# A convolution mixer with an expert layer: the last pair's pointwise product, the routing products and the coefficient products change places

## The chip, the core and the metric

The kernel runs on one core of one Trainium2 chip. The metric is device time in microseconds (us), the median over runs of one launch. Engines are named PE (TensorE), DVE (VectorE), ACT (ScalarE), POOL (GpSimd) and SP (SyncE). Each of them works through its own list of instructions in order, and semaphores order one list against another. SP, ACT and POOL also issue DMA transfers; a transfer that such an engine issues stands in that engine's list like any other instruction.

## The reference, cut to what matters

Sixteen images of 128 channels and 16 x 16 pixels go through a mixer and then through eight gated experts, top 2. The change lies in the mixer, where routing weights turn into filter coefficients:

```python
r = relu(conv1x1(relu(conv1x1(x, rw_fc1))), rw_conv); r = conv1x1(r, rw_fc2)
routeing = softmax(r.mean(axis=(2, 3)).reshape(Bn, NF, MED), axis=1)          # NF = 4, MED = 256
s = conv3x3(relu(conv3x3(x, sp_fc1)), sp_fc2)
spatial_routeing = softmax(s.mean(axis=(2, 3)).reshape(Bn, NF, MED), axis=1)
xp = star_scale * square(relu(einsum(x, w_pw1))) + star_bias
xf = rfft2(xp)
weight = einsum('bfc,hwf->bhwc', routeing, complex_weights)
spatial_weight = einsum('bfc,hwf->bhwc', spatial_routeing, spatial_weights)
out = einsum(xp * spatial_weight + irfft2(xf * weight), w_pw2)
```

So for each of 512 (image, filter) columns a softmax over four filters is taken, and its result is multiplied with two tables of coefficients, one of the Fourier filter and one of the spatial filter.

## The kernel before, in words

Images are handled in 8 pairs. **Phase A** (helper `phase_a`, once in each engine's list) goes over the pairs: normalise, transpose, pointwise product (`star_matmul`, L880 to 888: two products into banks `ps_pw`), 3 x 3 convolution (L903 to 907), two 1 x 1 products, and the Fourier transform (`forward`, L890 to 894). The last two pairs are deferred: the pointwise product of pair 7 and the transforms of pairs 6 and 7 come later.

**The stretch between the phases** is where the change lies. PE works out the coefficients of the Fourier filter (L924 to 931, "coefficient products", into bank `ps_x[0]`), then the routing logits (L934 to 950, "routing products", for which `r_cat` must have come from DVE), then pair 7's pointwise product (L951), then `forward` of pair 6, and then it waits for `coef` and for the first rows of `RS`. DVE forms the tap sums (L1219 to 1237), the low parts of the coefficients (L1239 to 1243), then the softmax: logits (L1247), maximum over four (L1251), difference (L1253), sum over four (L1256), reciprocal (L1258), product (L1260), and the low part of the result (L1263); behind these come the copies of pair 6's spectrum (L1187) and the scale of pair 7 (`star_scale`, L1181). ACT copies the high parts of the coefficients (L744 to 746), takes the exponential (L750) and pair 7's ReLU (`star_relu`, L714), copies the high part of the routing weights (L753), issues four transfers of routing weights to DRAM (L757) and squares pair 7 (L720).

SP's list in this stretch: wait for the high and low coefficient parts (L452 to 454); eight small transfers `coef_hl` to `coef` (L456, L458); `turn_spectrum` of pairs 0 and 1, which is two transfers of 256 KB each (L464); wait for the routing weights (L473, L474); four transfers of 64 KB to DRAM (L477), beside the four that ACT issues; wait for all eight; two transfers back from DRAM into `RS` (L484). POOL's list: constants (L609 to 614), then the fold of pair 7 (`fold_rows`, L573 and L574), then an index table (L618).

**Phase B** (`phase_b`) goes over the pairs again: `filters` (L971) multiplies `coef` with `RS`, DVE and POOL form products with the spectra, PE transforms back and projects, and the tokens are ranked and sent to their experts by indirect transfers that POOL issues (L646). The expert layer follows in steps of two tiles (L1118, L1095, L1102), with its results scattered by POOL (L676).

Every float32 operand of a filter product is kept as a high and a low part, which stand in separate rows of `coef` and of `RS`.

Of the kernel before, what the change touches and what calls it, by code (L numbers as in the profile page):

```python
# [18 lines left out]
ALU = mybir.AluOpType  # L19
ACT = mybir.ActivationFunctionType  # L20
AX = mybir.AxisListType
F32 = mybir.dt.float32
# [152 lines left out]
def flat(ap):  # L175
    return ap.rearrange("p a n -> p (a n)")


def metaformer(nc, io):
    with ExitStack() as ctx:  # L180
        def sb(name, shape, dt=F32):
            return ctx.enter_context(nc.sbuf_tensor(name, shape, dt))
# [16 lines left out]
        route_b = sb("route_b", [P, NF * P])  # L199
# [42 lines left out]
        tap_k = sb("tap_k", [P, 5, QUART])  # L242
        rw_k = sb("rw_k", [P, QUART])
        lg = sb("lg", [P, NF, P])
        lmax = sb("lmax", [P, P])
        lsum = sb("lsum", [P, P])
        r_hl = sb("r_hl", [P, 2, NF, P], F32R)
# [29 lines left out]
        def area(tensor, first_col):  # L277
# [73 lines left out]
            "ident_in consts_in tab_in x_in0 x_in1 x_in2 x_in3 route_in w1_in w3_in w2_in w_hi w_lo pad_zero coef_zero mhalf_set coef_ps "  # L351
            "coef_hi coef_lo coef_in a_stats a_aggr a_eps a_rstd a_norm a_tr a_xc a_xp a_pw a_conv a_rw1 a_relu_s "
            "a_relu_r a_rw2 a_rsum a_rows a_relu a_sq a_star a_fold a_dft a_spec r_cols r_full r_taps r_mm "
            "r_log r_max r_sub r_exp r_sum r_rec r_norm r_hi r_lo r_out0 r_out1 r_rows0 r_rows1 b_w b_sw b_p b_cross b_u b_ud b_y "
# [64 lines left out]
        def routing_cols(s, c):  # L419
            at = (2 * s + c) * QUART  # L420
            return r_hl[at:at + BATCH].rearrange("n h f m -> n (h f) m").bitcast(F32)

        CONSTS = 16 * 8
        block = ctx.enter_context(nc.Block())

# [2 lines left out]
        def _(sp):  # L428
# [22 lines left out]

            sp.wait_ge(S["coef_zero"], 1)  # L452
            sp.wait_ge(S["coef_hi"], 2)
            sp.wait_ge(S["coef_lo"], 2)
            for r in range(4):
                sp.dma_start(coef[4 * r:4 * r + 4, 0:4, :].bitcast(F32), coef_hl[:, r // 2, 0:4 * P].rearrange(  # L456
                    "f (c k) -> f c k", c=4).bitcast(F32)).then_inc(S["coef_in"], 16)
                sp.dma_start(coef[16 + 4 * r:20 + 4 * r, 4:6, :].bitcast(F32), coef_hl[:, r // 2, 4 * P:4 * P + PIX].rearrange(  # L458
                    "f (c k) -> f c k", c=2).bitcast(F32)).then_inc(S["coef_in"], 16)
# [95 lines left out]
        def _(pool):  # L555
# [57 lines left out]
            for b in range(BUFS):  # L613
                pool.memset(q_power[:, b::BUFS], float(E ** b)).then_inc(S["q_iota"], 1)

            fold_rows(PAIRS - 1, 1)

            pool.iota(XR[:, :, :, DIM], [[4 * P, PAIRS], [1, 4]], base=0, channel_multiplier=4,  # L618
# [68 lines left out]
        def _(act):  # L687
# [53 lines left out]
            act.wait_ge(S["consts_in"], CONSTS)  # L741
            pair_loop(act, phase_a)

            act.wait_ge(S["coef_ps"], 1)  # L744
            act.activation(coef_hl[:, 0, 0:4 * P], ps_x[0][0:NF, :], ACT.Copy).then_inc(S["coef_hi"], 1)
            act.activation(coef_hl[:, 0, 4 * P:4 * P + PIX], sw_rows[:, :], ACT.Copy).then_inc(S["coef_hi"], 1)

            act.wait_ge(S["r_sub"], 1)
            lg_flat = flat(lg[:])
            act.activation(lg_flat, lg_flat, ACT.Exp).then_inc(S["r_exp"], 1)  # L750
            star_relu(PAIRS - 1)
            act.wait_ge(S["r_norm"], 1)
            act.activation(flat(r_hl[:, 0]), lg_flat, ACT.Copy).then_inc(S["r_hi"], 1)  # L753
            act.wait_ge(S["r_lo"], 1)
# [115 lines left out]
        def _(pe):  # L870
# [50 lines left out]
            pe.wait_ge(S["consts_in"], CONSTS)  # L921
            pair_loop(pe, phase_a)

            pe.wait_ge(S["tab_in"], 16 * 9)  # L924
            pe.wait_ge(S["a_spec"], 2 * (PAIRS - 2))
            n = 0
            for part in range(2):
                for cw, table in ((cw_a, sel), (cw_b, sel_b)):
                    mm = pe.matmul(ps_x[0][0:NF, :], cw[:, :, part], table[:, part, :], start=(n == 0), stop=(n == 3))
                    n += 1  # L930
            mm.then_inc(S["coef_ps"], 1)


            pe.wait_ge(S["route_in"], 64)  # L934
            pe.wait_ge(S["w_zero"], 2)
            pe.wait_ge(S["r_cat"], 6)
# [11 lines left out]
                        routing_product(0, c, rw_k[:, :], rw2[:, :], True, True)  # L948
                    mm = routing_product(1, c, tap_k[:, t, :], sp2[:, t], t == 0, t == 4)
            mm.then_inc(S["r_mm"], 1)  # L950
            star_matmul(PAIRS - 1, 1)  # L951
            pe.wait_ge(S["coef_lo"], 2)
            forward(PAIRS - 2, 0)
            pe.wait_ge(S["coef_in"], 16 * 8)
            pe.wait_ge(S["r_rows0"], 16)
            pe.wait_ge(S["a_relu"], 2 * PAIRS)

# [203 lines left out]
        def _(dve):  # L1161
# [71 lines left out]
            for g in range(2):  # L1233
# [2 lines left out]
                dve.tensor_copy(tap_k[HALF:P, 0:4, cols], taps[half, 1:TAPS:2, :]).then_inc(S["r_cat"], 1)  # L1236
                dve.tensor_copy(rw_k[half, cols], rsum[half, :]).then_inc(S["r_cat"], 1)

            dve.wait_ge(S["coef_hi"], 2)  # L1239
# [5 lines left out]
            dve.wait_ge(S["tab_in"], 16 * 9)  # L1245
            dve.wait_ge(S["r_mm"], 1)
            dve.scalar_tensor_tensor(out=flat(lg[:]), in0=ps_logit[:, :], scalar=1.0 / PIX, in1=route_b[:, :],  # L1247
                                     op0=ALU.mult, op1=ALU.add).then_inc(S["r_log"], 1)
            lg_f = lg[:].rearrange("p f m -> p m f")
            dve.wait_ge(S["r_log"], 1)  # L1250
            dve.tensor_reduce(lmax[:, :], lg_f, AX.X, ALU.max).then_inc(S["r_max"], 1)  # L1251
            dve.wait_ge(S["r_max"], 1)
            dve.tensor_tensor(lg[:], lg[:], lmax[:, :].unsqueeze(1).to_broadcast([P, NF, P]), ALU.subtract)\  # L1253
                .then_inc(S["r_sub"], 1)
            dve.wait_ge(S["r_exp"], 1)
            dve.tensor_reduce(lsum[:, :], lg_f, AX.X, ALU.add).then_inc(S["r_sum"], 1)  # L1256
            dve.wait_ge(S["r_sum"], 1)
            dve.reciprocal(lmax[:, :], lsum[:, :]).then_inc(S["r_rec"], 1)  # L1258
            dve.wait_ge(S["r_rec"], 1)
            dve.tensor_tensor(lg[:], lg[:], lmax[:, :].unsqueeze(1).to_broadcast([P, NF, P]), ALU.mult)\  # L1260
                .then_inc(S["r_norm"], 1)
# [381 lines left out]
```

## Time and profile before

| What | Value |
|---|---|
| Runs shown | 376.85, 384.1 and 381.91 us; median 381.91 us |
| Profiled execution | 382.48 us, of which the span of the trace is 380.7 us |
| Granted TensorE clock, mean of the profiled execution | 0.948 |
| Busy share of the span | PE 86%, PEld 72%, DVE 61%, POOL 59%, ACT 45% |
| DMA over the span | 38.38 MB, mean 101 GB/s |

PE is TensorE's products, PEld its weight loads. The shares are means over stages with different limits, so a stage is read by the wait that ends last in it. All durations below come from the one profiled execution.

### The profile page before, as it was taken

Reading aid. Unit: us, or ns where it says so; the run is one execution under the profiler, and the core shown is the slowest. Engines: PE = TensorE matmul, PEld = TensorE weight load, DVE = VectorE, ACT = ScalarE, POOL = GpSimd, SP = SyncE. Lnnn points to the kernel's source line nnn. Section 1 sums busy time; section 2 is a strip of 40 time slices with the busy share of each in tenths; the row PEclk is TensorE's granted clock in tenths of the full one; section 3 lists DMA queues with packets and bytes.
Section 4 is the critical chain, followed back from the end, with each engine's and each line's share of the span. In section 5 each row is a group of like instructions: output and inputs, shape, how many; then the busy total and the mean of one; then the engine's idle time right before and its main releaser. Section 6 shows DMA issues by size and latency. Waiting matters only on the chain.

```text
span 380.7 us, 7258 instructions
## 1 busy us (share of the span) xinstructions
PE 326.1 (86%) x2135; PEld 272.3 (72%) x2135; DVE 231.4 (61%) x720; ACT 170.4 (45%) x346; POOL 223.7 (59%) x257
## 2 busy tenths in 40 slices
PE   1899999997089999889839899989999999999930
PEld 0566666633048887768738889988999999999930
DVE  3376555346364559997977578785554544546844
ACT  1455555431122444226506544444654455546833
POOL 3376333130275865788887567167777777754560
PEclk9999999999579999998979999998999999999985
DMA  7991000002722224914131423223433222227535
GB/s 212 303 208 63 3 0 0 0 3 52 169 60 58 55 55 114 331 42 172 66 78 46 105 60 89 58 72 95 111 90 85 85 79 85 85 77 261 191 124 193
DMA packets 26074, 38.38 MB, mean 101 GB/s; under 512 B 5508, under 2 KB 16280, under 8 KB 25512
## 3 DMA queue, kind: packets, MB, share of 16 engines
q1 hardware_dynamic: 20408, 28.64, 27.2%
q0 software_dynamic: 4320, 8.92, 7.1%
q10 hardware_dynamic: 1312, 0.40, 0.4%
q8 instruction: 18, 0.29, 0.3%
q14 instruction: 16, 0.13, 0.1%
HBM read 22.16 MB, written 12.60 MB: 91 GB/s over the span
## 4 chain that ended last, share of the span: by engine, by line
PE 65%; POOL 12%; DVE 9%; DMA 6%; issue 5%; ACT 1%; ACTq 1%; SPq 0%; POOLq 0%; DVEq 0%
PE psum L1118 17%; PE psum L1102 11%; PE psum L905 8%; POOL xs_dram L646 6%; PE psum L1095 5%; PE psum L886 4%; PE psum L894 3%; PE psum L998 3%; PE psum L971 3%; POOL shared L631 2%; DMA rwc<-in_rwc 2%; PE psum L1087 2%; PE psum L1010 2%; PE psum L917 1%; POOL rstd L567 1%
## 5 line engine op out<-in xcount | busy, mean ns | idle before, releaser
L676 POOL DMA_INDIRECT y_dram<-spec,idx_scatter x71 | 69.4, 978 | 31.0 <-issue 17.7
L646 POOL DMA_INDIRECT xs_dram<-images,idx_dispatch x64 | 64.6, 1010 | 31.1 <-issue 18.2
L1118 PE MATMUL psum<-RS,xgt_hl 128*128 x142 | 51.8, 365 | 5.2 <-DVE shared L1509 4.0
L823 ACT ACTIVATE shared<-psum 128x384 f32<-128x384 f32 x71 | 34.3, 489 | 43.6 <-PE psum L1118 43.4
L1509 DVE TENSOR_TENSOR shared<-shared,psum 128x384 f32<-128x384 f32 x71 | 38.0, 552 | 21.7 <-ACT shared L823 21.2
L1118 PE MATMUL psum<-w_hi,xgt_hl 128*128 x142 | 48.8, 344 | 0.0
L1118 PE MATMUL psum<-w_lo,xgt_hl 128*128 x142 | 37.8, 348 | 0.0
L573 POOL TENSOR_TENSOR buf<-star 128x512 f32<-128x512 f32 (+1 forms) x8 | 10.2, 1270 | 44.8 <-DVE star L1181 44.8
L1515 DVE COPY spec<-psum 128x256 f32<-128x256 f32 (+1 forms) x36 | 15.1, 419 | 34.5 <-PE psum L1087 29.4
L971 PE MATMUL psum<-RS,coef 128*128 128x512 f32 x48 | 20.9, 511 | 14.5 <-DMA RS<-r_dram 11.4
L905 PE MATMUL psum<-images,sp 128*64 128x256 f32 x288 | 32.9, 381 | 0.0
L1118 PEld LDWEIGHTS psum<-RS,xgt_hl 128*128 128x128 f32 x142 | 27.4, 193 | 6.9 <-issue 6.9
L998 PE MATMUL psum<-inv,shared 128*128 128x256 f32 x128 | 31.1, 386 | 0.0
L1095 PE MATMUL psum<-ident,shared 128*128 128x128 f32 x213 | 29.7, 276 | 0.0
L818 ACT ACTIVATE xgt_hl<-psum 128x256 fp32r<-128x256 f32 (+1 forms) x36 | 13.7, 381 | 35.0 <-PE psum L1087 29.4
L905 PEld LDWEIGHTS psum<-images,sp 128*64 128x64 f32 x288 | 19.8, 136 | 12.5 <-issue 3.1
L1102 PE MATMUL psum<-spec,shared 128*128 x216 | 27.6, 278 | 0.4 <-DVE spec L1515 0.4
L1118 PEld LDWEIGHTS psum<-w_hi,xgt_hl 128*128 128x128 f32 x142 | 27.4, 193 | 0.0
L1102 PE MATMUL psum<-spec 128*128 x210 | 26.7, 277 | 0.7 <-DVE spec L1515 0.7
L1095 PEld LDWEIGHTS psum<-ident,shared 128*128 128x128 f32 x213 | 26.1, 144 | 1.3
L1118 PEld LDWEIGHTS psum<-w_lo,xgt_hl 128*128 128x128 f32 x142 | 26.5, 194 | 0.0
L1102 PEld LDWEIGHTS psum<-spec,shared 128*128 128x128 f32 x216 | 25.9, 194 | 0.6 <-issue 0.6
(196 smaller groups left out, 652.5 us busy)
## 6 DMA issues: line engine op xcount, KB each, us to landing
shared<-xs_dram SPq DMA_DIRECT2D x71, 65.0 KB, 1.9
star<-in_w SPq DMA_DIRECT2D x2, 1536.0 KB, 8.9
rw<-spec SPq DMA_DIRECT2D x8, 256.0 KB, 3.8
turned_b<-spec SPq DMA_DIRECT2D x8, 256.0 KB, 4.2
images<-y_dram SPq DMA_DIRECT2D x8, 256.0 KB, 4.5
out<-T SPq DMA_DIRECT2D x8, 256.0 KB, 2.0
spec<-in_w SPq DMA_DIRECT2D x1, 1536.0 KB, 6.3
shared<-in_sp_even SPq DMA_DIRECT2D x1, 1280.0 KB, 14.3
```

The lines of the kernel that those rows point to most:

```text
L646: pool.indirect_dma_start(xs_dram, bass.IndirectOffsetOnAxis(ap=idx_dispatch[:, b, k, t:t + 1], axis=0), XR[:, 2 * b + t // 4, t % 4, :], ...
L676: pool.indirect_dma_start(y_dram, bass.IndirectOffsetOnAxis(ap=idx_scatter[:, j:j + 1], axis=0), yo[:, b * P:b * P + P], None).then_inc(S[ ...
L823: act.activation(silu[j % 2], p_h1[j % 2][:, 0:HID], ACT.Silu).then_inc(S["f_silu"], 1)
L886: mm = pe.matmul(ps_pw[j][:, g * MED:(g + 1) * MED], xc[:, u, (2 * g + j) * P:(2 * g + j + 1) * P], wp1[:, :], start=True, stop=True)
L905: mm = pe.matmul(ps_conv[u][HALF * g:HALF * g + HALF, 0:PIX], sp1[:, t, :], xp[:, u, g, t // 3:t // 3 + SIZE, t % 3:t % 3 + SIZE], start=( ...
L971: pe.matmul(ps_w[n % 3][:, :], coef[:, ring[n], :], RS[:, :, :, ds(i, 1), :].rearrange("r c g b m -> r g c (b m)"), start=True, stop=True)\
L998: mm = pe.matmul(ps_v[u][m][:, g * PIX:(g + 1) * PIX], y_c[u][e][:, g * MED + m * P:g * MED + (m + 1) * P], inv[:, e, :], start=False, sto ...
L1095: mm = pe.transpose(p_ht[:, n, c * P:(c + 1) * P], hid[q % 2][n][:, c * P:(c + 1) * P], ident[:, :])
L1102: mm = pe.matmul(p_y[:, n * P:(n + 1) * P], hidt[q % 2][:, n * HID + c * P:n * HID + (c + 1) * P], w2s[:, c, cols], start=(c == 0), stop=( ...
L1118: mm = pe.matmul(h[:, 0:HID], xgt[j // 2 % 2][xs][:, j % 2 * P:j % 2 * P + P], w_hl[ws][:, cols], start=(n == 0), stop=(n == 2))
L1509: dve.tensor_tensor(hid[j // 2 % 2][j % 2], silu[j % 2], p_h3[j % 2][:, 0:HID], ALU.mult).then_inc(S["f_hid"], 1)
L1515: return dve.tensor_copy(yo[:, b:b + n], p_y[:, 0:n])
```

## The change

PE's list: pair 7's pointwise product comes first, then the routing products, then the coefficient products. DVE's list: the softmax no longer stands behind the low parts of the coefficients; these come after the softmax's product (L1260) and ahead of the low part of its result (L1263). The maximum and the sum over four are each made with two `tensor_tensor` instructions (128 x 256, then 128 x 128) where one `tensor_reduce` was; their scratch is `r1`. ACT's list: the copy of the spatial coefficients' high part comes first, the copy of the Fourier coefficients' high part after pair 7's ReLU. SP issues four coefficient transfers (high parts, `coef_in`) in place of eight and waits for the high parts alone; POOL issues the other four (low parts, `coef_in_low`) ahead of the fold of pair 7, behind a wait for `coef_lo`. PE waits for both counts before the filters.

```diff
+        def coef_rows(queue, r, done):
+            queue.dma_start(coef[4 * r:4 * r + 4, 0:4, :] ... coef_hl[:, r // 2, 0:4 * P] ...).then_inc(S[done], 16)
+            queue.dma_start(coef[16 + 4 * r:20 + 4 * r, 4:6, :] ... coef_hl[:, r // 2, 4 * P:4 * P + PIX] ...).then_inc(S[done], 16)
 # SP
             sp.wait_ge(S["coef_zero"], 1)
             sp.wait_ge(S["coef_hi"], 2)
-            sp.wait_ge(S["coef_lo"], 2)
-            for r in range(4):
-                (the two transfers of coef_rows)
+            for r in range(2):
+                coef_rows(sp, r, "coef_in")
 # POOL
+            pool.wait_ge(S["coef_zero"], 1)
+            pool.wait_ge(S["coef_lo"], 2)
+            for r in range(2, 4):
+                coef_rows(pool, r, "coef_in_low")
             fold_rows(PAIRS - 1, 1)
 # ACT
-            act.wait_ge(S["coef_ps"], 1)
-            act.activation(coef_hl[:, 0, 0:4 * P], ps_x[0][0:NF, :], ACT.Copy).then_inc(S["coef_hi"], 1)
+            act.wait_ge(S["tab_in"], 16 * 9)
             act.activation(coef_hl[:, 0, 4 * P:4 * P + PIX], sw_rows[:, :], ACT.Copy).then_inc(S["coef_hi"], 1)
             act.wait_ge(S["r_sub"], 1)
             act.activation(lg_flat, lg_flat, ACT.Exp).then_inc(S["r_exp"], 1)
             star_relu(PAIRS - 1)
+            act.wait_ge(S["coef_ps"], 1)
+            act.activation(coef_hl[:, 0, 0:4 * P], ps_x[0][0:NF, :], ACT.Copy).then_inc(S["coef_hi"], 1)
             act.wait_ge(S["r_norm"], 1)
 # PE
-            (the four coefficient products, then_inc coef_ps)
+            star_matmul(PAIRS - 1, 1)
             (the routing products, then_inc r_mm)
-            star_matmul(PAIRS - 1, 1)
+            (the four coefficient products, then_inc coef_ps)
             pe.wait_ge(S["coef_lo"], 2)
             forward(PAIRS - 2, 0)
-            pe.wait_ge(S["coef_in"], 16 * 8)
+            pe.wait_ge(S["coef_in"], 16 * 4)
+            pe.wait_ge(S["coef_in_low"], 16 * 4)
 # DVE
-            (wait coef_hi 2, the two low parts of the coefficients)
             dve.wait_ge(S["r_mm"], 1)
             (logits)
-            dve.tensor_reduce(lmax[:, :], lg_f, AX.X, ALU.max).then_inc(S["r_max"], 1)
+            dve.tensor_tensor(lg_two, lg[:, 0:2], lg[:, 2:4], ALU.max).then_inc(S["r_max"], 1)
+            dve.wait_ge(S["r_max"], 1)
+            dve.tensor_tensor(lmax[:, :], lg2[:, 0], lg2[:, 1], ALU.max).then_inc(S["r_max"], 1)
             (difference; wait for the exponential)
-            dve.tensor_reduce(lsum[:, :], lg_f, AX.X, ALU.add).then_inc(S["r_sum"], 1)
+            dve.tensor_tensor(lg_two, lg[:, 0:2], lg[:, 2:4], ALU.add).then_inc(S["r_sum"], 1)
+            dve.wait_ge(S["r_sum"], 1)
+            dve.tensor_tensor(lsum[:, :], lg2[:, 0], lg2[:, 1], ALU.add).then_inc(S["r_sum"], 1)
             (reciprocal, product)
+            (wait coef_hi 2, the two low parts of the coefficients)
             dve.wait_ge(S["r_hi"], 1)
             (low part of the routing weights)
```

## Rows read from the trace of the kernel before

**Rows 1.** Chain that ended last, in order of time: start us, us, what.

```profile
80.71 3.80 PE psum L929 x8
84.51 4.45 PE psum L942 x24
...
95.68 0.70 DVE r_hl L1263
...
97.87 3.15 DMA r_dram<-r_hl
...
101.09 2.77 DMA RS<-r_dram
...
103.95 3.19 PE psum L971 x6
...
205.45 2.28 DMA xs_dram<-images,idx_dispatch
```

**Rows 2.** Timeline of SP's DMA issues: start us, us, line, transfer.

```profile
86.58 0.73 SPq L456 DMA_DIRECT2D coef<-coef_hl  x1
...
91.11 0.58 SPq L458 DMA_DIRECT2D coef<-coef_hl  x1
91.78 1.39 SPq L464 DMA_DIRECT2D rw<-spec  x2
93.22 1.74 SPq L464 DMA_DIRECT2D turned_b<-spec  x2
96.44 2.11 SPq L477 DMA_DIRECT2D r_dram<-r_hl  x4
101.09 1.28 SPq L484 DMA_DIRECT2D RS<-r_dram  x2
```

**Rows 3.** Stretch: us; PE, PEld, DVE, ACT, POOL busy; PEclk, DMA share, GB/s.

```profile
93.00:100.50 7.50, 0.00 (x0) 0.00 (x0) 4.87 (x8) 1.96 (x4) 0.00 (x0) 0.66 0.97 209
```

**Rows 4.** Timeline, PE and DVE, from the taps to the routing products.

```profile
82.55 0.17 DVE L1237 COPY rw_k<-rsum 64x8 f32<-64x8 f32 x1
...
88.87 1.99 PE L886 MATMUL psum<-wp,images 128*128 128x256 f32 x8
```

**Rows 5.** Timeline, ACT and DVE, the softmax and the coefficient parts.

```profile
84.55 0.59 ACT L745 ACTIVATE coef_hl<-psum 4x512 fp32r<-4x512 f32 x1 [3.23 <-PE psum L929]
...
85.47 0.68 DVE L1240 TENSOR_TENSOR coef_hl<-psum,coef_hl 4x512 fp32r<-4x512 f32 x1 [2.76 <-ACT coef_hl L746]
...
86.08 0.40 DVE L1242 TENSOR_TENSOR coef_hl<-sw_rows,coef_hl 4x256 fp32r<-4x256 f32 x1
...
89.78 1.04 DVE L1251 TENSOR_REDUCE lmax<-lg 128x128 f32<-128x512 f32 x1
...
91.58 0.63 ACT L750 ACTIVATE lg<-lg 128x512 f32<-128x512 f32 x1 [6.14 <-DVE lg L1253]
...
92.12 1.06 ACT L714 ACTIVATE buf<-psum 128x512 f32<-128x512 f32 x2
92.24 1.03 DVE L1256 TENSOR_REDUCE lsum<-lg 128x128 f32<-128x512 f32 x1 [0.69 <-ACT lg L750]
```

**Rows 6.** Line L1503: count, duration ns min/median/max, start of first and last, shapes.

```profile
L1503 DVE TENSOR_TENSOR xgt_hl<-psum,xgt_hl x36: 286/416/420, 195.8 to 356.1; 128x256 fp32r<-128x256 f32 x35, 128x128 fp32r<-128x128 f32 x1
```

**Rows 7.** Timeline, POOL and DVE: POOL's fold, its issues, what stands beside them.

```profile
100.50 1.26 POOL L573 TENSOR_TENSOR buf<-star 128x512 f32<-128x512 f32 x1 [16.82 <-DVE star L1181]
...
160.78 0.95 POOL L646 DMA_INDIRECT xs_dram<-images,idx_dispatch  x1 [0.30 <-issue]
...
163.07 0.24 POOL L636 TENSOR_SCALAR shift<-mv 128x4 f32<-128x4 f32 x1
...
185.13 3.67 DVE L1311 TENSOR_TENSOR w_lo<-star,RS 128x512 fp32r<-128x512 f32 x6
186.16 3.47 POOL L646 DMA_INDIRECT xs_dram<-images,idx_dispatch  x1 [0.30 <-issue]
189.70 2.90 POOL L636 TENSOR_SCALAR shift<-mv 128x4 f32<-128x4 f32 x1
```

More of the change, by code:

```diff
@@ L244, in metaformer @@
         lg = sb("lg", [P, NF, P])
+        lg2 = r1[:, :].rearrange("p (f m) -> p f m", f=2)
         lmax = sb("lmax", [P, P])
@@ L353, in metaformer @@
             "a_relu_r a_rw2 a_rsum a_rows a_relu a_sq a_star a_fold a_dft a_spec r_cols r_full r_taps r_mm "
-            "r_log r_max r_sub r_exp r_sum r_rec r_norm r_hi r_lo r_out0 r_out1 r_rows0 r_rows1 b_w b_sw b_p b_cross b_u b_ud b_y "
+            "r_log r_max r_sub r_exp r_sum r_rec r_norm coef_in_low r_hi r_lo r_out0 r_out1 r_rows0 r_rows1 b_w b_sw b_p b_cross b_u b_ud b_y "
             "b_vt b_vts b_w2 b_t b_stats b_aggr b_eps b_rstd b_shift b_norm b_turned0 b_turned1 b_tr b_tnt "
@@ L421, in routing_cols @@
             return r_hl[at:at + BATCH].rearrange("n h f m -> n (h f) m").bitcast(F32)
+        def coef_rows(queue, r, done):
+            queue.dma_start(coef[4 * r:4 * r + 4, 0:4, :].bitcast(F32), coef_hl[:, r // 2, 0:4 * P].rearrange(
+                "f (c k) -> f c k", c=4).bitcast(F32)).then_inc(S[done], 16)
+            queue.dma_start(coef[16 + 4 * r:20 + 4 * r, 4:6, :].bitcast(F32), coef_hl[:, r // 2, 4 * P:4 * P + PIX].rearrange(
+                "f (c k) -> f c k", c=2).bitcast(F32)).then_inc(S[done], 16)
         CONSTS = 16 * 8
@@ L453, in _ @@
             sp.wait_ge(S["coef_hi"], 2)
-            sp.wait_ge(S["coef_lo"], 2)
-            for r in range(4):
[L456 to L459, printed above, removed]
+            for r in range(2):
+                coef_rows(sp, r, "coef_in")
             def turn_spectrum(i, u):
@@ L922, in _ @@
             pair_loop(pe, phase_a)
[L924 to L931, printed above, removed]
+            star_matmul(PAIRS - 1, 1)
             pe.wait_ge(S["route_in"], 64)
@@ L950, in _ @@
             mm.then_inc(S["r_mm"], 1)
-            star_matmul(PAIRS - 1, 1)
+            pe.wait_ge(S["tab_in"], 16 * 9)
+            pe.wait_ge(S["a_spec"], 2 * (PAIRS - 2))
+            n = 0
+            for part in range(2):
+                for cw, table in ((cw_a, sel), (cw_b, sel_b)):
+                    mm = pe.matmul(ps_x[0][0:NF, :], cw[:, :, part], table[:, part, :], start=(n == 0), stop=(n == 3))
+                    n += 1
+            mm.then_inc(S["coef_ps"], 1)
             pe.wait_ge(S["coef_lo"], 2)
             forward(PAIRS - 2, 0)
-            pe.wait_ge(S["coef_in"], 16 * 8)
+            pe.wait_ge(S["coef_in"], 16 * 4)
+            pe.wait_ge(S["coef_in_low"], 16 * 4)
             pe.wait_ge(S["r_rows0"], 16)
@@ L1237, in _ @@
                 dve.tensor_copy(rw_k[half, cols], rsum[half, :]).then_inc(S["r_cat"], 1)
+            dve.wait_ge(S["tab_in"], 16 * 9)
+            dve.wait_ge(S["r_mm"], 1)
+            dve.scalar_tensor_tensor(out=flat(lg[:]), in0=ps_logit[:, :], scalar=1.0 / PIX, in1=route_b[:, :],
+                                     op0=ALU.mult, op1=ALU.add).then_inc(S["r_log"], 1)
+            lg_two = lg2[:, 0:2]
+            dve.wait_ge(S["r_log"], 1)
+            dve.tensor_tensor(lg_two, lg[:, 0:2], lg[:, 2:4], ALU.max).then_inc(S["r_max"], 1)
+            dve.wait_ge(S["r_max"], 1)
+            dve.tensor_tensor(lmax[:, :], lg2[:, 0], lg2[:, 1], ALU.max).then_inc(S["r_max"], 1)
+            dve.wait_ge(S["r_max"], 2)
+            dve.tensor_tensor(lg[:], lg[:], lmax[:, :].unsqueeze(1).to_broadcast([P, NF, P]), ALU.subtract)\
+                .then_inc(S["r_sub"], 1)
+            dve.wait_ge(S["r_exp"], 1)
+            dve.tensor_tensor(lg_two, lg[:, 0:2], lg[:, 2:4], ALU.add).then_inc(S["r_sum"], 1)
+            dve.wait_ge(S["r_sum"], 1)
+            dve.tensor_tensor(lsum[:, :], lg2[:, 0], lg2[:, 1], ALU.add).then_inc(S["r_sum"], 1)
+            dve.wait_ge(S["r_sum"], 2)
+            dve.reciprocal(lmax[:, :], lsum[:, :]).then_inc(S["r_rec"], 1)
+            dve.wait_ge(S["r_rec"], 1)
+            dve.tensor_tensor(lg[:], lg[:], lmax[:, :].unsqueeze(1).to_broadcast([P, NF, P]), ALU.mult)\
+                .then_inc(S["r_norm"], 1)
             dve.wait_ge(S["coef_hi"], 2)
@@ L1243, in _ @@
                               coef_hl[:, 0, 4 * P:4 * P + PIX].bitcast(F32), ALU.subtract).then_inc(S["coef_lo"], 1)
[L1245 to L1250, printed above, removed]
-            dve.tensor_reduce(lmax[:, :], lg_f, AX.X, ALU.max).then_inc(S["r_max"], 1)
[L1252 to L1255, printed above, removed]
-            dve.tensor_reduce(lsum[:, :], lg_f, AX.X, ALU.add).then_inc(S["r_sum"], 1)
[L1257 to L1261, printed above, removed]
             dve.wait_ge(S["r_hi"], 1)
```

## Prediction

> **What bounds the kernel now.** I read the chain that ended last first, since PE's 86% is a mean over stages. From 80.7 to 104.0 us it passes the coefficient products, the routing products, the softmax on DVE and ACT, the way of the routing weights to DRAM, and the way back into `RS`, on which the first filter product waits [rows 1]. So this stretch ends with a landing, not with PE. Then I read the queue that issues most of those transfers. SP works through one list: eight coefficient issues from 86.58 to 91.69, then the four transfers of two spectra (91.78 to 94.96), then, once the routing weights are there, four to DRAM from 96.44, then the loads at 101.09 [rows 2]. Third, the stretch from 93.0 to 100.5: the DMA engines are 97% busy at 209 GB/s [rows 3]. That is 1.57 MB, the four spectrum transfers of 256 KB and the eight of routing weights of 64 KB. The loads into `RS` start 0.6 us after this drain ends. What the chain shows as a landing of `r_dram` is thus the end of a full DMA stretch that began with the spectra, whose start is set by SP.
>
> **PE and DVE up to the softmax: 1.65 us earlier.** The routing products need the last tap copy, which ends at 82.72; pair 7's pointwise product needs 1.7 to 2.0 us from 80.7 on and fills PE until about 82.6 [rows 1, 4]. The routing products then start at about 82.8 in place of 84.45 and end at 87.3. The coefficient products that stood ahead of them now stand behind them.
>
> **Pairwise maximum and sum: 0.3 us each.** The reduction over four takes 1.04 (maximum) and 1.03 us (sum) [rows 5]. In their place come a 128 x 256 and a 128 x 128 `tensor_tensor`; the nearest rows have 0.416 and 0.286 us [rows 6], with the steps between them 0.73 to 0.77. Bounds: nothing saved, if the strided slices cost as the reduction does, and 0.4 each. I take 0.3.
>
> **The low parts cost DVE 0.4 us of that.** The two instructions take 1.01 us (85.47 to 86.48 [rows 5]). They now stand between the softmax's product and the low part of its result, where DVE earlier waited about 0.7 us for ACT's copy. The routing weights are complete at 96.38 [rows 1] minus 1.65 minus 0.6 plus 0.4, about 94.5: 1.85 us earlier. ACT's four transfers to DRAM start then too, and `star_square` behind them moves with them.
>
> **SP: 2.8 us later.** SP waits for the copy of the Fourier coefficients' high part. That copy needs the coefficient products (87.3 plus 3.9, as from 80.7 to ACT's start at 84.55 [rows 1, 5], so 91.2), and in ACT's list it stands behind the exponential and pair 7's two ReLUs: 91.58 minus 1.95, so 89.6, plus 0.6 and 1.06, so 91.25 [rows 5]. Plus its 0.59, the wait ends at 91.85, and the first issue comes at 91.95 in place of 86.58. Eight issues took 5.11 us, so four take 2.6 [rows 2]: SP reaches the spectra at 94.6 in place of 91.78. Moving half the issues away saves 2.5 us, the later start costs 5.35. Behind the spectra (3.2 us) the four to DRAM start at 97.8 in place of 96.44, however early their data are ready, and their issue ends at 99.9, 1.35 later.
>
> **The drain: the 2.8 us go through.** The DMA engines begin their full stretch 1.2 us after the first spectrum issue. The same 1.57 MB now start at 95.8, with ACT's four among the first, and at 209 GB/s [rows 3] they end at 103.3 in place of 100.5. The loads into `RS` follow at 103.9, the first filter product at 106.75 in place of 103.95. I price the drain by the trace. The Trainium skill ("DMA: Bandwidth & Descriptors", section "Where 436 GB/s comes from") puts the ceiling at 435 GB/s; by that estimate the bytes need 3.6 us, the issues would end last, and the sum would be plus 1.35. The trace does not agree here: 209 GB/s at 97% busy. Bounds of this term: plus 1.35 (only SP's issues count) and plus 4.4 (the routing products start no earlier than before, and with them the coefficient products end 1.65 later still).
>
> **POOL's four transfers: hidden.** They wait for the low parts, which are ready at about 93.85. No plain POOL issue stands in this trace. Nearest are the indirect ones, 0.95 plus a gap of 0.30, and the longest, 3.47; a cheap bound is SP's 0.58 [rows 2, 7]. By 1.25 each they end at 98.9, and with a landing 1.3 us after the issue [rows 1] at 100.2, six us before the filters need them. Behind them in POOL's list stands the fold of pair 7: two of 1.26 us, earlier from 100.50, when DVE's scale was done [rows 7]. The scale comes 1.85 us earlier now, so the fold runs from about 98.9 to 101.4, and PE asks for it only after the first six filter products, 3.2 us after 106.75. The wait of PE for `coef_lo` (93.85) delays `forward` of pair 6 and the copies of its spectrum to about 96.3; the next to want those is a later pair. All this is covered by the wait for `RS`; without that cover the fold would come next.
>
> **Sum.** All of phase B and of the expert layer hangs on the first filter product, so plus 2.8 us moves the end as much: 382.48 becomes 385.3. The profiled execution lies 0.57 above the median of the runs, 381.91; on that median the sum is 384.7.
>
> **The rivals.** (1) **The routing weights carry their 1.85 us through.** Their data are ready earlier, and half of them leave from ACT's list at once. It would need SP to issue the other half at 94.6, ahead of the spectra, or the spectra to drain in no time. SP's list is serial, and 97% busy speaks against the other. Time: 380.1. Chance 6%.
>
> (2) **POOL's four transfers become the bound, and the kernel is slower by more.** Place: the count `coef_in_low` before the filters. It decides once one issue takes over 2.9 us (from 93.85, four must land by 106.75). For it: POOL's issue at 186.16 took 3.47 and the small operation at 189.70 took 2.90 in place of 0.24, both while DVE ran its subtractions with two operands in SBUF [rows 7], and DVE now has such work when POOL's issues begin (a subtraction, two copies, two scales). By 3.47 plus the gap, four end at 108.6, land at 109.9, plus 3.15: 387.9. The Trainium skill says so in its own way ("SBUF — State Buffer", section "SBUF: two separate sides"): a transfer issued from GpSimd has its descriptors written by that engine, and some VectorE operations lock it out meanwhile, so such transfers should go by SP or ACT. The two long rows agree in kind; no row here shows a plain POOL transfer. Against it: that DVE work adds to under 4 us in all, and six us of cover remain. Chance 10%.
>
> (3) **The later stretch falls out otherwise.** The stall at 186 to 192.6 stands on a part of the chain where POOL sends tokens; it costs 2.5 plus 2.7 us. If the new phase lets DVE's subtractions miss POOL there, 5.2 us come back: 379.5. But their start hangs on the same filter products, so the shift moves both alike. Chance 10%.
>
> (4) **It does not do what it says**: the routing products wait, the softmax is no faster. Then the 4.4 of the upper bound: 386.3. Chance 8%. That is inside the range.
>
> My forecast has the remaining 66%: 384.7, its own terms from plus 1.35 to plus 4.4, and the median of three runs may lie off by some 3 us, since three runs of before spread over 7.25.
>
> **How the numbers follow.** The predicted time is 384.7, plus 0.7% on the median. The range goes from 379.5, where rivals 1 and 3 lie, to 389.0, which takes in rival 2 and the upper end of the spread. Two per cent of 381.91 is 7.6 us, about what a measurement of this kernel can tell from no change. Faster by that (under 374.3) no case reaches: 2%. Slower by that (over 389.5) needs rival 2 with more than its price, or the forecast with the worst of the spread: 6%. Within it 92%.
>
> **What will show it.** SP's list: first `coef` issue near 92, first spectrum near 94.6, the four to DRAM near 97.8, `RS` near 103.9. DVE: end of the low part of the routing weights near 94.5. DMA: a full stretch from about 95.8 to 103.3. The first filter product near 106.75, released by `RS` (right) or by POOL's transfers (rival 2). If ACT's copy of the coefficients comes much before 91, or the drain is shorter than 7 us, the sum is too high; if the first filter product comes at 106.75 and the end does not move, the delay was absorbed in the expert layer and my step from there to the end is wrong.

## The result and the profile after

The changed kernel takes **385.42 us** (median of 11 runs, 383.94 to 389.42) against 381.59 for the kernel before in the same rounds (11 runs, 376.85 to 384.1). Ratio 1.0121, interval [1.0096, 1.0147] (the ratio is an estimate over all the runs; the two medians alone make 1.0100). So it is slower, by less than 2%. The forecast was 384.7, with a range of 379.5 to 389.0.

The profiled execution took 384.90 us against 382.48. First the chain that ended last in the changed kernel, by time (start us, us, what), which answers to [rows 1]:

```profile
81.58 1.73 PE psum L895 x8
...
97.56 1.01 SPq L468
...
99.93 1.84 SPq L481
...
103.40 2.78 DMA r_dram<-r_hl
106.23 2.79 DMA RS<-r_dram
109.27 3.20 PE psum L980 x6
```

In [rows 1] the chain comes to the way to DRAM from DVE's low part of the routing weights. Here it comes from SP's own issues (SPq): two spectrum transfers, then the first routing transfers. The routing weights no longer set the time; SP's list does. (Ahead of 97.56 the profile follows the chain back over DVE's copy of pair 6's spectrum. Releasers in it are inferred, and in the program SP does not wait for that copy.)

SP's issues and ACT's in the changed kernel (timeline: start us, us, line, transfer, number), which answer to [rows 2]:

```profile
92.79 0.72 SPq L426 DMA_DIRECT2D coef<-coef_hl  x1
...
95.33 3.27 ACTq L766 DMA_DIRECT2D r_dram<-r_hl  x4
95.50 1.39 SPq L468 DMA_DIRECT2D rw<-spec  x2
96.94 2.89 SPq L468 DMA_DIRECT2D turned_b<-spec  x2
99.93 3.90 SPq L481 DMA_DIRECT2D r_dram<-r_hl  x4
106.23 1.28 SPq L488 DMA_DIRECT2D RS<-r_dram  x2
109.27 3.20 PE L980 MATMUL psum<-RS,coef 128*128 128x512 f32 x6 [10.74 <-DMA RS<-r_dram]
```

The second pair of spectrum transfers took 2.89 us to issue, not 1.74, and the four routing transfers 3.90, not 2.11. PE waits 10.74 us for `RS`, and for nothing else.

Stretches of the changed kernel (us; PE, PEld, DVE, ACT, POOL busy; PEclk, DMA share, GB/s), which answer to [rows 3]:

```profile
98.00:99.00 1.00, 0.53 (x1) 0.00 (x0) 0.43 (x1) 0.30 (x1) 0.00 (x0) 0.50 0.80 116
...
101.00:102.00 1.00, 0.00 (x0) 0.00 (x0) 0.00 (x0) 0.00 (x0) 1.00 (x2) 0.50 0.98 225
...
103.00:104.00 1.00, 0.00 (x0) 0.00 (x0) 0.00 (x0) 0.00 (x0) 0.15 (x1) 0.50 0.58 87
104.00:105.00 1.00, 0.00 (x0) 0.00 (x0) 0.00 (x0) 0.00 (x0) 0.00 (x0) 0.50 0.82 88
105.00:106.00 1.00, 0.00 (x0) 0.00 (x0) 0.00 (x0) 0.00 (x0) 0.00 (x0) 0.50 0.55 59
```

In [rows 3] the whole stretch runs at 0.97 and 209 GB/s up to its end. Here it runs much like that until 103, with a dip to 116 GB/s from 98 to 99, and then three microseconds follow at 59 to 88 GB/s. In them only SP's half of the routing weights is on its way (a half: the four transfers of 64 KB that one queue issues, from two of the four groups of rows of `r_hl`).

**The measure for what follows** is the stretch from the end of the last two-product group of the tap phase (80.72 before, 81.58 after: an execution's own start shifts it by up to 2.2 us) to the first filter product. It is 23.23 us before and 27.69 after, **4.46 longer**.

### The profile page after: what moved, and what is told of

Same layout as the page of the kernel before. It is cut to its first block, busy times and chain, and to the rows that moved or that the text cites. A ratio compares the mean times of both kernels' runs of the same rounds, so it can differ in the third digit from the quotient of the medians.

```text
span 383.2 us, 7262 instructions
## 1 busy us (share of the span) xinstructions
PE 326.9 (85%) x2135; PEld 273.5 (71%) x2135; DVE 230.1 (60%) x722; ACT 170.3 (44%) x346; POOL 222.7 (58%) x261
## 4 chain that ended last, share of the span: by engine, by line
PE 70%; DVE 16%; DMA 5%; issue 3%; SPq 2%; ACT 1%; POOL 1%; ACTq 0%; POOLq 0%; DVEq 0%
PE psum L1127 19%; PE psum L1111 11%; PE psum L914 8%; PE psum L1104 5%; PE psum L1007 4%; PE psum L895 4%; PE psum L903 4%; PE psum L980 3%; PE psum L1019 2%; DMA rwc<-in_rwc 2%; PE psum L1096 2%; DVE w_lo L1323 2%; PE psum L926 1%; PE psum L942 1%; PE psum L1001 1%
## 5 line engine op out<-in xcount | busy, mean ns | idle before, releaser
L654 POOL DMA_INDIRECT xs_dram<-images,idx_dispatch x64 | 62.9, 983 | 31.5 <-issue 17.8
L980 PE MATMUL psum<-RS,coef 128*128 128x512 f32 x48 | 21.2, 517 | 13.8 <-DMA RS<-r_dram 10.7
```

The costliest lines, as they stand in the source:

```text
L654: pool.indirect_dma_start(xs_dram, bass.IndirectOffsetOnAxis(ap=idx_dispatch[:, b, k, t:t + 1], axis=0), XR[:, 2 * b + t // 4, t % 4, :], ...
L980: pe.matmul(ps_w[n % 3][:, :], coef[:, ring[n], :], RS[:, :, :, ds(i, 1), :].rearrange("r c g b m -> r g c (b m)"), start=True, stop=True)\
```

## The experiments

Every kernel here computes the whole reference. "The loads" is the time, into the stretch, at which SP issues the transfers into `RS`.

| kernel | the loads | stretch | ratio to before [95%] | median us |
|---|---|---|---|---|
| before | 20.37 | 23.23 | 1 | 381.59 |
| after | 24.65 | 27.69 | 1.0121 [1.0096, 1.0147] | 385.42 |
| e1_spectra_first | 19.08 | 22.13 | 0.9939 [0.9906, 0.9971] | 379.49 |
| e2_low_on_sp | 25.36 | 28.44 | 1.0145 [1.0109, 1.0182] | 387.53 |
| e3_reduce | 24.89 | 27.89 | 1.0117 [1.0076, 1.0158] | 385.94 |
| e7_weights_first | 20.08 | 24.62 | 1.0030 [0.9996, 1.0063] | 382.76 |
| e4_pool_only | 20.34 | 23.35 | 1.0012 [0.9986, 1.0037] | 381.85 |
| e5_pair_only | 20.29 | 23.15 | 0.9998 [0.9976, 1.0020] | 381.49 |
| e6_pool_pair | 19.73 | 22.77 | 0.9982 [0.9955, 1.0009] | 381.54 |
| e8_spectra_weights_coef | 18.54 | 21.67 | 0.9954 [0.9924, 0.9984] | 380.70 |
| e11_act_waits | 23.35 | 26.38 | 1.0088 [1.0053, 1.0122] | 385.78 |
| e9_one_queue | 19.75 | 22.72 | 0.9968 [0.9941, 0.9995] | 380.68 |
| e10_three_queues | 18.84 | 21.86 | 0.9926 [0.9897, 0.9955] | 379.87 |
| e12_mixed_halves | 24.28 | 27.41 | 1.0084 [1.0047, 1.0121] | 386.10 |

Each ratio is to the kernel before on the same chip (its medians there: 381.39 for e1, e2, e3, e7; 382.01 for e4, e5, e6, e8; 382.12 for e9, e10, e11; 383.08 for e12). Most ratios go with the stretches, about one for one: plus 4.46 us gives 1.0121 (4.6 us), plus 5.21 gives 1.0145 (5.5 us), plus 1.39 gives 1.0030 (1.1 us), minus 1.56 (e8) gives 0.9954 (1.8 us). So the stretch is where the time goes. Two kernels gained more than their stretch: e1 2.3 us for 1.10, at the edge of its interval, and e10 2.8 us for 1.37, beyond it. What the rest of e10's gain is stays open.

### e1: the spectra ahead of the coefficients in SP's list

On the changed kernel:

```
+ sp.wait_ge(S["r_mm"], 1)
+ for i in range(2): turn_spectrum(i, i)
  sp.wait_ge(S["coef_zero"], 1)
  sp.wait_ge(S["coef_hi"], 2)
  for r in range(2): coef_rows(sp, r, "coef_in")
- sp.wait_ge(S["r_mm"], 1)
- for i in range(2): turn_spectrum(i, i)
```

> The changed kernel with one edit: in SP's list the transfers of the spectra of pairs 0 and 1 stand ahead of the four coefficient transfers. I measure the stretch from the end of the last two-product group of phase A to the first filter product: 23.2 us before the change, 27.7 after. Theory (SP's order: the spectra stand behind a coefficient copy that now comes late, and SP's half of the routing weights behind the spectra): spectra issued from about 6.9 us into the stretch, the coefficients end when the routing weights are ready (13.7), both halves leave together from 13.9, drain in 2.8 us, loads at 18.7, stretch about 21.7, 6 us less than the changed kernel and 1.6 less than the kernel before; time some 379 to 381 us, below the kernel before. Rival (GpSimd's four transfers, or the low parts ahead of the softmax's end on DVE, are what delays): stretch stays near 27.7 and the time near 385.

The loads came 5.57 us earlier than in the changed kernel and the stretch was 22.13. The loss is SP's order, whole: with the spectra ahead of the late wait, the same change is faster than before. SP's and ACT's issues in this kernel (timeline, as above):

```profile
89.28 1.77 SPq L464 DMA_DIRECT2D turned_b<-spec  x2
...
94.87 2.31 ACTq L766 DMA_DIRECT2D r_dram<-r_hl  x4
95.06 2.16 SPq L481 DMA_DIRECT2D r_dram<-r_hl  x4
100.20 1.29 SPq L488 DMA_DIRECT2D RS<-r_dram  x2
103.25 3.19 PE L980 MATMUL psum<-RS,coef 128*128 128x512 f32 x6 [5.18 <-DMA RS<-r_dram]
```

Both halves leave together, 13.75 and 13.94 us into the stretch, behind spectra that are already gone, and issue in 2.3 and 2.2 us.

### e2 and e3: the change's other two parts taken back

e2 puts the low-part transfers back on SP:

```
- pool: wait coef_zero, coef_lo; for r in range(2, 4): coef_rows(pool, r, "coef_in_low")
+ sp.wait_ge(S["coef_lo"], 2)
+ for r in range(2, 4): coef_rows(sp, r, "coef_in_low")
```

> The changed kernel with GpSimd's part undone: the four low-part transfers stand in SP's list, behind the four high ones and a wait for the low parts. Theory (SP's order): the spectra go 2.6 us later, SP's half of the routing weights drains alone at the end, stretch 29.2 to 30.3 us (27.7 in the changed kernel), time 1.5 to 2.6 us above the changed kernel. Rival (GpSimd's issues take time from the other queues, which is why SP's and ACT's issues were longer in the changed kernel than before): the issues of the spectra go back to 0.6 to 1.0 us each, and the stretch is 27.7 or less.

It lost 0.75 us more, where 1.5 to 2.6 were expected. In the new order POOL's part is worth that little, not the 2.5 us of four issues, since with SP later ACT's half is already issued when the spectra come, and they issue in 1.39 and 1.73 us again. One stretch of it, to be read beside 104 to 105 of the changed kernel: again SP's half alone, again 87 GB/s.

```profile
106.00:107.00 1.00, 0.00 (x0) 0.00 (x0) 0.00 (x0) 0.00 (x0) 0.00 (x0) 0.50 0.86 87
```

e3 puts the reductions back:

```
- dve.tensor_tensor(...)  # maximum and sum, pairwise, two each
+ dve.tensor_reduce(lmax, lg_f, AX.X, ALU.max)
+ dve.tensor_reduce(lsum, lg_f, AX.X, ALU.add)
```

> The changed kernel with the maximum and the sum over four made by one reduction each again. Theory: the first reduction delays the exponential by 0.3 us, pair 7's ReLUs and ACT's coefficient copy with it, so SP starts 0.3 later; the second delays only the routing weights, which wait for SP anyway. Stretch 28.0 us (27.7), time plus 0.3. Rival (the softmax is still on the path in full): 28.3, plus 0.6. If SP's start hangs on the coefficient products and not on ACT: plus 0.

Plus 0.20 us in the stretch: less than the 0.6 that the two pairs save on DVE, because SP, not DVE, sets the start of its half. Its ratio does not differ from that of the change.

### e7: the routing weights ahead of the spectra in SP's list

```
+ sp.wait_ge(S["r_hi"], 1); sp.wait_ge(S["r_lo"], 1)
+ (the four routing_rows transfers)
  sp.wait_ge(S["r_mm"], 1)
  for i in range(2): turn_spectrum(i, i)
- (the same waits and transfers)
```

> The changed kernel with one edit: in SP's list the four transfers of routing weights to DRAM stand ahead of the spectra, behind the coefficients. Theory: both halves leave together 13.9 us into the stretch and are in DRAM by 18.6 us; but the loads into RS are issued behind the spectra and share SP's queue with 1 MB of them, so they land late: stretch about 24.2 us, 3.5 less than the changed kernel, 1 more than the kernel before. If the loads do not wait for the spectra's bytes: about 22.2 us.

This is rival 1 built: the loads came at 20.08, 4.57 earlier than in the changed kernel. But 1 MB of spectra now stood ahead of them, and from their issue to the first filter product it took 4.54 us (3.04 after, 2.86 before):

```profile
99.33 1.93 SPq L468 DMA_DIRECT2D turned_b<-spec  x2
101.38 1.81 SPq L488 DMA_DIRECT2D RS<-r_dram  x2
105.92 3.19 PE L980 MATMUL psum<-RS,coef 128*128 128x512 f32 x6 [7.67 <-DMA RS<-r_dram]
```

### e4, e5, e6: the other two parts alone, on the kernel before

e4 moves the low-part transfers to POOL; the order of the products stays. e5 makes the reductions pairwise. e6 does both.

```
e4:  sp:   wait coef_hi; coef_rows(sp, 0..1)
     pool: wait coef_zero, coef_lo; coef_rows(pool, 2..3)   # ahead of the fold
e5:  the two tensor_reduce become two tensor_tensor each
```

> The kernel before with GpSimd's part alone: four high-part transfers on SP behind the high parts, four low-part ones on GpSimd. SP reaches the spectra 2.7 us earlier, right behind the routing products. Theory A (the drain is one sum of bytes at 209 GB/s): it starts 2.7 us earlier and is bound by the routing weights' own issue, so the loads come 1 to 1.5 us earlier, stretch 22.0 us (23.2 before). Theory B (the routing weights' 512-byte packets have a rate of their own, about 90 GB/s per queue, 180 to 190 with two): their drain still starts at their issue and takes 2.8 us, stretch 22.7 to 23.0. Rival (GpSimd's transfers land last): stretch over 23.5.

> The kernel before with the pairwise maximum and sum alone. The routing weights are ready 0.6 us earlier, SP is free of the spectra by then. Theory A (one sum of bytes at 209 GB/s behind the spectra): the drain began with the spectra, nothing gained, stretch 23.2. Theory B (512-byte packets have their own rate per queue): part of the 0.6 comes through, stretch 22.7 to 23.0. Time within 0.6 us of before.

> The kernel before with GpSimd's part and the pairwise maximum and sum, but PE's, ACT's and DVE's old order. The spectra are out of the way early and the routing weights ready 0.6 us earlier: the gains of the two parts add, stretch 22.0 to 22.5 us, time 0.7 to 1.2 us below before. If the new order of PE, ACT and DVE were the good part of the change, this would be no better than before.

**e4 shows a second limit beside the prediction's drain.** Here the first spectrum issue comes 8.26 us into the stretch (at 89.92) in place of 11.06, so 2.8 us earlier. If one drain of 1.57 MB were all that set the end, the loads would come earlier too, by as much of the 2.8 as the routing weights, ready no sooner than before, leave of it (1 to 1.5 us were expected). They did not move, and the stretch was 23.35, longer than either theory had it. Timeline and stretches of e4:

```profile
91.35 1.75 SPq L467 DMA_DIRECT2D turned_b<-spec  x2
97.35 2.07 ACTq L764 DMA_DIRECT2D r_dram<-r_hl  x4
97.39 2.00 SPq L480 DMA_DIRECT2D r_dram<-r_hl  x4
102.00 1.28 SPq L487 DMA_DIRECT2D RS<-r_dram  x2
105.01 3.19 PE L979 MATMUL psum<-RS,coef 128*128 128x512 f32 x6 [11.48 <-DMA RS<-r_dram]
```

```profile
96.00:97.00 1.00, 0.00 (x0) 0.00 (x0) 0.37 (x1) 0.59 (x1) 0.00 (x0) 1.00 0.00 0
...
99.00:100.00 1.00, 0.00 (x0) 0.00 (x0) 0.00 (x0) 0.48 (x1) 0.00 (x0) 0.50 0.98 175
100.00:101.00 1.00, 0.00 (x0) 0.00 (x0) 0.81 (x2) 0.67 (x2) 0.00 (x0) 0.50 1.01 167
```

From 96 to 97 the DMA engines are empty: the spectra are through, and the routing weights not yet ready. Yet the loads come 4.61 us after SP's first routing issue, as before (96.44 to 101.09, so 4.65). In the kernel before, then, **the issue of the two halves plus a way of 4.65 us** gives the same end by itself, without any spectra in front.

e5 gained next to nothing (23.15), as the theory of one drain had it: the routing weights left 0.55 us earlier (15.17 us into the stretch, not 15.72), but the spectra were then still in front of them (SP's four issues took 2.69 us, not 2.11), and the loads moved by only 0.08:

```profile
93.98 1.39 SPq L465 DMA_DIRECT2D rw<-spec  x2
98.09 2.69 SPq L478 DMA_DIRECT2D r_dram<-r_hl  x4
103.21 1.29 SPq L485 DMA_DIRECT2D RS<-r_dram  x2
```

They came 9.23 us after the first spectrum issue; in the kernel before it was 9.31 (91.78 to 101.09). In e6 the spectra are out of the way as well, and 0.64 us comes through to the loads (the stretch was 22.77; 22.0 to 22.5 were expected). So the kernel before has **two limits that end within 0.1 us of each other**: some 9.3 us from the first spectrum issue, the full DMA stretch, and some 4.6 us from the first routing issue. Moving one of them earlier buys nothing. None of the three moves the time by more than its interval.

### e8: spectra, routing weights, coefficients

On the changed kernel, SP's coefficient transfers stand behind its routing weights, and DVE makes `r_lo` ahead of the two low parts of the coefficients:

```
  sp:  spectra; then wait r_hi, r_lo and the four routing_rows;
       then wait coef_zero, coef_hi and coef_rows(sp, 0..1); then the RS loads
  dve: r_lo ahead of the two subtractions of coef_lo
```

> The changed kernel with SP's list in the order spectra, routing weights, four coefficient transfers, loads; and on DVE the low part of the routing weights ahead of the low parts of the coefficients. Theory (SP's order): routing weights ready 13.3 us into the stretch, both halves leave at once, in DRAM by 17.5, loads issued at 18.2, stretch about 21.2 us, 2 us less than the kernel before, 6.5 less than the changed kernel; time 378 to 380.5 us. Rival (GpSimd's four transfers, now half a microsecond later, land last): PE waits for them and not for RS, stretch about 22.

21.67 us, the shortest stretch of all (21.2 was expected). Timeline of ACT's and SP's issues, then two pieces of the chain that ended last:

```profile
95.07 2.08 ACTq L766 DMA_DIRECT2D r_dram<-r_hl  x4
95.11 2.00 SPq L477 DMA_DIRECT2D r_dram<-r_hl  x4
```

```profile
99.32 0.58 SPq L428
...
100.01 2.88 DMA RS<-r_dram
```

Both halves leave 13.60 and 13.64 us into the stretch, up to 0.3 us earlier than in e1. The coefficient issues fit into the way of the routing weights almost whole: the last ends at 99.90, and the loads follow 0.11 us later. In this chain it is SP's coefficient issues, not the landing of the routing weights, that come last before the loads, so SP's list still holds them back a little; by how much no run shows. Ratio 0.9954; its interval overlaps that of e1.

### e11: ACT's half held back

On the changed kernel, to see what the meeting of ACT's half and the spectra costs:

```
  act.wait_ge(S["r_lo"], 1)
+ act.wait_ge(S["b_turned0"], 32)
  (ACT's four routing_rows transfers)
```

> The changed kernel with one wait more: ACT's half of the routing weights waits until pair 0's spectrum has landed, so it leaves some 3.8 us later than it could. Theory (the halves hurt when apart: ACT's packets slow the spectra and their issue, and SP's half then drains alone at 88 GB/s): the four spectrum issues take 3.2 us again (4.3 in the changed kernel), SP's half starts 17.1 us into the stretch (18.35), both halves drain together at some 170 GB/s, loads issued at 22.4 (24.65), stretch about 25.4 us (27.7), time 1.5 to 2.3 us below the changed kernel though half of the data leaves later. Rival (one sum of bytes that must drain from the first spectrum on): loads at 24.65 or later, stretch 27.7 or more.

Making an engine wait longer gave 1.31 us of the stretch back (the ratios, 1.0088 and 1.0121, have overlapping intervals; the gain is read from the trace). Timeline and one stretch:

```profile
95.43 1.39 SPq L468 DMA_DIRECT2D rw<-spec  x2
96.86 1.82 SPq L468 DMA_DIRECT2D turned_b<-spec  x2
98.79 3.44 SPq L481 DMA_DIRECT2D r_dram<-r_hl  x4
100.32 2.74 ACTq L767 DMA_DIRECT2D r_dram<-r_hl  x4
```

```profile
102.00:103.00 1.00, 0.00 (x0) 0.00 (x0) 0.00 (x0) 0.00 (x0) 0.00 (x0) 0.50 1.01 197
```

The spectra issue in 3.2 us again and SP's half starts 17.30 us into the stretch, not 18.35. The two halves drain together, with no tail at 88 GB/s. From 97 to 104 every microsecond shows a DMA share of 0.87 to 1.01. The loads come 9.41 us after the first spectrum issue, about as before the change (9.31), and not 10.73 as in the changed kernel; they are 2.98 us later than before, where the first spectrum issue is 2.88 later. SP's own routing issue stays long, 3.44 us, as it stands right behind the spectra. The expectation of 25.4 left that out; measured 26.38.

### e9, e10, e12: what the drain of a half depends on

e9 and e10 are made on e8, e12 on the changed kernel:

```
e9:  ACT issues all eight routing_rows transfers, the halves in turn; SP none
e10: for copy in range(2 - c): on SP and ACT (three each); POOL issues routing_rows(s, 1, 1)
e12: sp: routing_rows(c, 0, copy)    act: routing_rows(c, 1, copy)   # two of each half
```

> The version with SP's list spectra, routing weights, coefficients, and the low part of the routing weights first on DVE (stretch 21.67 us, loads issued at 18.54), with one edit: ACT issues all eight transfers of routing weights, SP none. Theory (512-byte packets go at 88 GB/s on one queue, 170 on two): first bytes at 14.8, end at 20.8, loads at 21.4, stretch about 24.5 us. Rival (only the issues count, eight of 0.5 us in a row, then one landing of 2.8): loads at 20.5, stretch 23.6.

> The same version with the eight transfers of routing weights on three queues: three on SP, three on ACT, two on GpSimd ahead of its coefficient transfers. With two queues the DMA engines are 98 to 101% busy at 170 GB/s, so theory: a third queue saves issue time only, under 0.4 us, stretch 21.3 to 21.7 us. Rival (each queue adds its own 88 GB/s): loads at 17.5, stretch 20.6. Third: GpSimd's transfers land later than those of SP and ACT, stretch over 21.7.

> The changed kernel with the eight transfers of routing weights dealt out otherwise: SP issues two of each half in place of one whole half, ACT the other two of each. Question left open by the two runs on one and three queues: one whole half alone at the end of SP's queue went at 88 GB/s, but both halves in turn on ACT's queue alone at some 133. If what counts is which rows stand in a queue (a half alone is slow whatever the queue): SP's last 256 KB go at some 130 GB/s, 2.0 us in place of 2.9, loads issued at 23.7 in place of 24.65, stretch 26.8 us (27.7). If what counts is the queue (SP's is slow for such packets behind the spectra): tail of 88 GB/s again, stretch 27.5 or more.

In e9 eight transfers of one queue are 1.2 us behind four and four of two (the loads at 19.75 against 18.54). Both expectations were too long: one queue, with both halves in turn, moves 131 to 135 GB/s, not 88. That is no more than the pace of its issues, the first and the last of which are

```profile
95.42 0.35 ACTq L761 DMA_DIRECT2D r_dram<-r_hl  x1
...
98.90 0.45 ACTq L762 DMA_DIRECT2D r_dram<-r_hl  x1
```

Eight transfers of 64 KB in these 3.93 us are 133 GB/s, so the most that one queue can carry is not shown. The issues end 1.9 us later than in e8, and the loads lose 1.2 of that. One stretch each of e9 and of e12, where SP's queue is again the only one left:

```profile
98.00:99.00 1.00, 1.00 (x2) 0.34 (x1) 0.52 (x1) 0.00 (x0) 1.00 (x3) 0.50 0.84 135
```

```profile
105.00:106.00 1.00, 0.00 (x0) 0.00 (x0) 0.00 (x0) 0.00 (x0) 0.00 (x0) 0.50 0.82 117
```

At a like busy share, 0.82 to 0.86, a queue alone moved 87 to 88 GB/s with rows of one half and 117 to 135 with rows of both. SP reads two of the four groups of rows of `r_hl` in the changed kernel and in e12, there both of one half, here one of each. So which rows are under way together matters. But e12 also issued slowly (4.04 us, with only 56 GB/s from 104 to 105) and gained 0.28 us, between the two outcomes expected of it. Whether the rows alone or also the depth of the queue limit the lone half stays open. In e10 a third queue gained nothing: POOL's two landed 3.6 us after their issue (SP's 2.7, ACT's 2.5), and the stretch was 21.86 against 21.67.

**Versions that beat both kernels:** e10 (0.9926), e1 (0.9939), e8 (0.9954) and, barely, e9 (0.9968); their intervals overlap, so no order among them is shown. e1 is the smallest edit.

## Why the prediction came out as it did

The times below are on the clock of [rows 1]: what the changed kernel's trace has, less the 0.86 us by which its stretch starts later; the lines shown are as the trace has them.

- **PE and DVE: right.** Routing products at 82.93 (said 82.8), logits done by DVE from 87.55 on (PE's routing products were to end at 87.3).
- **Pairwise: right.** A pair takes 0.42 and 0.29 us and 0.78 from start to start (said 0.73 to 0.77). DVE in the changed kernel, to be read beside the 1.04 of [rows 5]:

```profile
89.14 0.42 DVE L1254 TENSOR_TENSOR r<-lg 128x256 f32<-128x256 f32 x1
89.59 0.29 DVE L1256 TENSOR_TENSOR lmax<-r 128x128 f32<-128x128 f32 x1
89.92 0.69 DVE L1258 TENSOR_TENSOR lg<-lg,lmax 128x512 f32<-128x512 f32 x1
...
94.62 0.67 DVE L1275 TENSOR_TENSOR r_hl<-lg,r_hl 128x512 fp32r<-128x512 f32 x1
```

- **The low parts: right.** The last row ends at 95.29, so the routing weights are complete at 94.43 (said 94.5): 1.95 us earlier than before, and none of it reaches `RS`, which lands later.
- **SP, 2.8 later: right up to the spectra.** First coefficient issue 91.93 (said 91.95; from 86.58 that is 5.37, not the 5.35 of the text, and nothing hangs on it), first spectrum issue 94.64 (said 94.6). The four to DRAM were said for 97.8 and came at 99.07.
- **The drain: this step failed, in its length.** It took the full DMA stretch for the only bound and moved it as one block: "the same 1.57 MB", "with ACT's four among the first", at the 209 GB/s of [rows 3], so that the loads would again come 9.3 us after the first spectrum issue. That the delay of the spectra goes through is borne out by e11, where the loads are 2.98 us later than before. But in the changed kernel the way from the first spectrum issue to the loads takes 10.73 us, not 9.31: **1.42 longer**, because ACT's half went ahead among the spectra and SP's half was left to drain by itself. From 103 to 106 only 234 KB move; at 209 GB/s they would take 1.1 us (an estimate from these rows). With both halves held together (e11) the way was 9.41, with the four last transfers taken from both halves (e12) 10.36. That the DMA stretch was not the only bound (e4) did not matter for a shift to later. The whole sum, read from SP's rows after and [rows 1, 2]:

| term | us |
|---|---|
| first spectrum issue later (11.06 to 13.92 into the stretch) | +2.86 |
| SP's wait for the routing weights behind the spectra, gone (1.48 to 0.10) | -1.38 |
| the four spectrum issues longer (3.18 to 4.33) | +1.15 |
| from SP's first routing issue to the loads (4.65 to 6.30) | +1.65 |
| from the loads to the first filter product (2.86 to 3.04) | +0.18 |
| sum | +4.46 |

  The second to the fourth row make the 1.42. The first two make 1.48, about the prediction's lower bound (plus 1.35: only SP's issues count); e11 shows that it is not reached even without the meeting with ACT's half. The third row is that meeting: e11 takes it away, and the issues are back to 3.2 us, though POOL's transfers are still there. The fourth holds SP's longer issue, 3.90 against 2.11, right behind the spectra, and the half that drains alone; the two are not priced apart. The forecast came out inside its range because this miss, 1.42 and 0.18, is small against the range, not because the drain was priced rightly.
- **The bounds.** The upper bound of plus 4.4 was meant for a softmax that starts no earlier; the stretch reached it by another way. On the runs it is plus 3.8 (medians) to 4.6 (ratio), inside the range.
- **POOL's four transfers: right, hidden.** They issued in 0.81, 0.55, 0.52 and 0.52 us and landed 2.4 to 4.8 us after their issue, long before the first filter product. The price taken (0.95 plus 0.30) was too high, the landing of 1.3 too short; neither shows. The Trainium skill's warning ("SBUF — State Buffer", section "SBUF: two separate sides") that VectorE can lock such issues out did not come true for these four, but they hardly test it: from the first issue at 95.36 to the end of the last DVE ran one instruction, a copy out of PSUM from 96.86 on. The first issue comes 0.67 us after the low parts were ready, and 0.66 in e8, where DVE was idle. **Rival 2 is out**: PE waits for `RS` and nothing else. The fold began at 99.65 (100.51 in the row below), 0.85 us earlier than before and not the 1.6 that were said, since ACT's longer issues hold `star_square` back; it did no harm.

```profile
95.36 0.81 POOL L426 DMA_DIRECT2D coef<-coef_hl  x1 [10.81 <-DVE coef_hl L1272]
...
100.51 1.26 POOL L577 TENSOR_TENSOR buf<-star 128x512 f32<-128x512 f32 x1 [2.79 <-DVE star L1190]
```

- **Rival 1** (the gain carried through) is out in the change, and e7 shows that putting the routing weights first is not enough either: then the loads queue behind the spectra. It comes true when the spectra are gone before: e1 and e8.
- **Rival 3** (the later stretch) is half seen. In the profiled execution POOL's stall under DVE's subtractions is smaller; beside [rows 7] (3.47 and 2.90):

```profile
189.26 3.67 DVE L1323 TENSOR_TENSOR w_lo<-star,RS 128x512 fp32r<-128x512 f32 x6
191.06 1.50 POOL L654 DMA_INDIRECT xs_dram<-images,idx_dispatch  x1 [0.30 <-issue]
192.63 0.39 POOL L644 TENSOR_SCALAR shift<-mv 128x4 f32<-128x4 f32 x1
```

  That goes with an end only 2.45 us later than in the execution of before, though the first filter product comes 5.32 later; that the stall is the reason was not tested by itself. And from that product to the last instruction the 14 profiles take 271.9 to 276.8 us, and not by the length of the stretch (before 276.8, after 273.9, e1 273.0, e2 275.0), and the medians show the stretch's loss nearly whole. So it is a matter of single executions, and the step "moves the end as much" holds for the runs, not for this profile.
- **Rival 4** is out: the softmax is faster, as said.

## What to carry to other kernels

A queue that one engine issues in order is a resource with its own chain: before a late-waiting transfer is put into its list, ask which ready ones stand behind it, and put those first. A full DMA stretch beside the critical path need not be the only bound; look whether a transfer's own issue plus its way explains the end without it, and test it by moving the traffic alone and the data alone. Where two bounds end together, moving one of them earlier buys nothing, and moving one later costs time. When transfers that drained side by side are pulled apart in time, the one left alone need not go faster for having the engines to itself: here 88 GB/s, against 167 to 175 for the two together.

## What the hardware showed that was not expected

- Issue time depends on what is queued: SP's four routing issues took 2.00 us with the spectra gone (e8) and 3.90 right behind 1 MB of them in the changed kernel, the first 1.84 and the last 0.43; with ACT's half held back until then they took 3.44 (e11).
- A high DMA share is not a rate: 88 GB/s at 0.82 with one half alone, 135 at 0.84 with both on one queue at the pace of its issues, 167 to 175 at 0.98 to 1.01 on two queues (so 84 to 88 for each half, about what the half alone moves), all for the same kind of transfer to DRAM. By the Trainium skill ("DMA: Bandwidth & Descriptors", section "Issuing engines are not separate DMA queues"), issuing from several engines saves only the time of issuing, since the same 16 DMA engines do the work. The runs agree: a third queue gained nothing (e10), and the 1.2 us by which e9 with its one queue is behind e8 are no more than the 1.9 us by which its issues end later.
